# Cross attention's output projection in three products of 16-bit halves, and scatters sent between the pieces of the weight split

### What is the reference?

```python
def _L0_xattn_ref(query, key, value, in_proj_weight, in_proj_bias, out_proj_weight, out_proj_bias, lambda_q1, ...):
    # B, T, D = 32, 112, 256; S = 375 context positions; H, hd, sd = 16, 16, 8
    q = query @ qw.T + qb;  k = key @ kw.T + kb;  v = value @ vw.T + vb      # split in 16 heads of 16
    q1, q2 = (q[..., :sd], q[..., sd:]);  k1, k2 = (k[..., :sd], k[..., sd:])
    a1 = softmax(einsum('bhtd,bhsd->bhts', q1, k1) * SCALING)
    a2 = softmax(einsum('bhtd,bhsd->bhts', q2, k2) * SCALING)
    lam = exp(dot(lambda_q1, lambda_k1)) - exp(dot(lambda_q2, lambda_k2)) + LAMBDA_INIT
    attn_output = einsum('bhts,bhsd->bhtd', a1 - lam * a2, v) * (1.0 - LAMBDA_INIT)
    attn_output = attn_output.transpose(0, 2, 1, 3).reshape(B, T, D)
    return attn_output @ out_proj_weight.T + out_proj_bias                  # the product of the change

x = _layernorm(x + _L0_attn_ref(x, ...))
x = _layernorm(x + _L0_xattn_ref(x, ctx_1024, ctx_1024, ...))
x = _layernorm(x + _L0_ffn_ref(x, ...))    # 8 experts of width 1024, two per token
```

### Which lines change?

The 128 x 256 output weights are split once into a 16-bit high part (ScalarE) and the 16-bit rest (VectorE). The transposed heads are copied to 16 bits by ScalarE, and VectorE subtracts that copy from the PSUM bank to get the 16-bit rest; the bank counts as read after VectorE's subtraction. The projection is six 16-bit products (for each of the two halves of the width: high x high, high x rest, rest x high) in place of two in float32. The four indirect DMAs that scatter a pair of batches were issued ahead of the weight split; now one follows each of its three pieces, and the fourth comes after the store of the halves.

```diff
@@ -724,7 +724,10 @@
         recip = ph.sb("recip", [T, nb, UNITS], F32)
         prod = ph.sb("prod", [T, nb, 8 * DH], F32)
         heads = ph.sb("heads", [T, nb, D], F32)
-        heads_t = ph.sb("heads_t", [128, nb, KD, T], F32)
+        w_out_hi = ph.sb("w_out_hi", [128, KD, D], F16)
+        w_out_lo = ph.sb("w_out_lo", [128, KD, D], F16)
+        heads_hi = ph.sb("heads_hi", [128, nb, KD, T], F16)
+        heads_lo = ph.sb("heads_lo", [128, nb, KD, T], F16)
         x_in = ph.sb("x_in", [T, nb, D], F32)
         x_bias = ph.sb("x_bias", [T, nb, D], F32)
         r = ph.sb("r", [T, nb, D], F32)
@@ -802,6 +805,7 @@
                                 "slots_ready", "scattered"))
         table_ops, pad_ready, padding_ready, padded, w_first = (ph.sem(s) for s in (
             "table_ops", "pad_ready", "padding_ready", "padded", "w_first"))
+        w_out_hi_ready, w_out_ready, heads_hi_ready = (ph.sem(s) for s in ("w_out_hi_ready", "w_out_ready", "heads_hi_ready"))
         x_stored, pad_first, first_loaded = (ph.sem(s) for s in ("x_stored", "pad_first", "first_loaded"))
         pieces = 3
         piece = CUT // pieces
@@ -910,13 +914,15 @@
                 pool.wait_ge(power_ready, 3)
                 pool.wait_ge(consts_loaded, 16 * consts)
 
-                def scatter(n, b):
-                    wait(pool, slots_ready, n + 1)
-                    for k in range(2):
+                def scatter(n, ready, at):
+
+                    if at < 2 * len(ready):
+                        b, k = ready[at // 2], at % 2
+                        wait(pool, slots_ready, n + 1)
                         pool.indirect_dma_start(routed[:, :], bass.IndirectOffsetOnAxis(ap=slot_i[:, k, b:b + 1], axis=0),
                                                 rows[:, b, :], None).then_inc(scattered, 16)
 
-                def split_weights(b):
+                def split_weights(b, group, ready):
                     wait(pool, ew_loaded, 16 * (b + 1))
                     wait(pool, ew_stored, 16 * b)
                     for i in range(pieces):
@@ -930,6 +936,7 @@
                         wait(pool, ew_hi_ready, n)
                         pool.tensor_tensor(ew_half[:, 1, cols], ew_big[:, cols], ew_half[:, 0, cols],
                                            ALU.subtract).then_inc(ew_ready, 1)
+                        scatter(group, ready, i)
                     wait(pool, ew_ready, pieces * (b + 1))
                     pool.dma_start(w_halves[b], ew_half[:]).then_inc(ew_stored, 16)
 
@@ -951,10 +958,10 @@
                         wait(pool, small_ready, 4 * b + 3)
                         pool.tensor_tensor(small[:, p, 3:4], small[:, p, 2:3], power[:, 2:3], ALU.mult).then_inc(small_ready, 1)
                     n, ready = batches_to_scatter(c)
-                    for b in ready:
-                        scatter(n, b)
                     if on(c + 2):
-                        split_weights(c + 2)
+                        split_weights(c + 2, n, ready)
+                    for at in range(pieces if on(c + 2) else 0, 4):
+                        scatter(n, ready, at)
                 pool.wait_ge(ew_stored, 16 * B)
                 pool.wait_ge(scattered, 32 * B)
 
@@ -974,8 +981,8 @@
                         nc.scalar.activation(neg_mx[:, p, h], bank[0:16, 0:T], ACT.Copy, scale=-1.0).then_inc(read[name], 1)
                     elif name == "heads":
                         wait(act, full["proj"], b - nb + 1)
-                        nc.scalar.activation(heads_t[:, p], bank[:, 0:KD * T].rearrange("p (k t) -> p k t", k=KD),
-                                             ACT.Copy).then_inc(read[name], 1)
+                        nc.scalar.activation(heads_hi[:, p], bank[:, 0:KD * T].rearrange("p (k t) -> p k t", k=KD),
+                                             ACT.Copy).then_inc(heads_hi_ready, 1)
                     elif name == "turn":
                         wait(act, full["score"], b - nb + 1)
                         nc.scalar.activation(y_t[:, p], bank[:, 0:KD * T].rearrange("p (k t) -> p k t", k=KD),
@@ -1003,6 +1010,7 @@
                         if (c, e) == LAMBDA_AT[1]:
                             wait(act, lam_ready, 2)
                             nc.scalar.activation(lam[:, 2:4], lam[:, 0:2], ACT.Exp).then_inc(lam_ready, 1)
+                            nc.scalar.activation(w_out_hi[:], w_out[:], ACT.Copy).then_inc(w_out_hi_ready, 1)
                         for name in ("turn", "row1", "score", "heads", "row0"):
                             at, lag = READ_AT[name]
                             if at == e and on(c + lag):
@@ -1039,6 +1047,8 @@
                     nc.vector.tensor_scalar(coef[:, 1:2], coef[:, 1:2], 1.0 / (1.0 - LAMBDA_INIT), lam[:, 5:6],
                                             ALU.mult, ALU.mult).then_inc(consts_ready, 1)
                     dve.wait_ge(consts_ready, 1)
+                    dve.wait_ge(w_out_hi_ready, 1)
+                    nc.vector.tensor_tensor(w_out_lo[:], w_out[:], w_out_hi[:], ALU.subtract).then_inc(w_out_ready, 1)
 
                 def normalise(b, h):
                     p = b % nb
@@ -1180,6 +1190,11 @@
                             at, lag = READ_AT[f"out{h}"]
                             if at == e and on(c + lag):
                                 normalise(c + lag, h)
+                        if e == READ_AT["heads"][0] and on(c - 1):
+                            b = c - 1
+                            wait(dve, heads_hi_ready, b + 1)
+                            nc.vector.tensor_tensor(heads_lo[:, b % nb], bank[:, 0:KD * T].rearrange("p (k t) -> p k t", k=KD),
+                                                    heads_hi[:, b % nb], ALU.subtract).then_inc(read["heads"], 1)
                         if e == READ_AT["proj"][0] and on(c - 1):
                             b = c - 1
                             p = b % nb
@@ -1336,10 +1351,11 @@
                             last = nc.tensor.transpose(bank[:, k * T:(k + 1) * T], heads[:, p, 128 * k:128 * k + 128], ident[0:T, 0:T])
                     elif name == "proj":
                         if b == 0:
-                            wait(pe, consts_loaded, 16 * consts)
+                            wait(pe, w_out_ready, 1)
                         wait(pe, read["heads"], b + 1)
-                        for k in range(KD):
-                            last = nc.tensor.matmul(bank[0:T, 0:D], heads_t[:, p, k], w_out[:, k, :], start=k == 0, stop=k == KD - 1)
+                        terms = [(k, ht, wt) for k in range(KD) for ht, wt in ((heads_hi, w_out_hi), (heads_hi, w_out_lo), (heads_lo, w_out_hi))]
+                        for at, (k, ht, wt) in enumerate(terms):
+                            last = nc.tensor.matmul(bank[0:T, 0:D], ht[:, p, k], wt[:, k, :], start=at == 0, stop=at == len(terms) - 1)
                     elif name == "turn":
                         wait(pe, y_ready, b + 1)
                         for k in range(KD):
```

### Where does the old version spend its time?

The page is one execution under the profiler, slowest core; times in us unless marked ns, Lnnn a source line. Parts: engine busy times, 40 slices in busy tenths (PEclk is TensorE's granted clock), DMA queues, the critical chain, the costliest instruction groups (busy, mean ns, idle before and its releaser), DMA issues. The chain is left out here.

```text
span 1744.4 us, 46425 instructions
## 1 busy us (share of the span) xinstructions
PE 1569.2 (90%) x17664; PEld 1193.2 (68%) x17664; DVE 1124.1 (64%) x2617; ACT 904.4 (52%) x2175; POOL 755.1 (43%) x916
## 2 busy tenths in 40 slices
PE   4899999996999999899999999948999999999991
PEld 2577777774466666566666656527898898898891
DVE  5566666663888888778787898743444444444443
ACT  2344544444467766666566666623444444444444
POOL 6334434431676556776487658631212212212112
PEclk9999999997799999999899999968999999999996
DMA  6766666653565554555365556357767767767745
GB/s 177 195 189 188 188 191 190 183 154 69 161 158 154 155 147 110 158 147 151 120 166 143 147 143 165 103 159 253 277 219 257 275 219 261 276 214 265 275 133 178
DMA packets 205510, 318.93 MB, mean 183 GB/s; under 512 B 61001, under 2 KB 174057, under 8 KB 205289
## 3 DMA queue, kind: packets, MB, share of 16 engines
q1 hardware_dynamic: 182696, 248.71, 47.2%
q0 software_dynamic: 21504, 66.19, 12.8%
q10 hardware_dynamic: 1088, 1.07, 0.2%
HBM read 224.52 MB, written 91.03 MB: 181 GB/s over the span
## 5 line engine op out<-in xcount | busy, mean ns | idle before, releaser
L1174 DVE TENSOR_REDUCE cross_mx<-cross_bank_max 112x2 f32<-112x750 f32 x512 | 462.4, 933 | 116.6 <-PE cross_bank_max L1289 114.0
L992 ACT ACTIVATE cross_probs<-cross_bank_score 125x448 f32<-125x448 f32 x768 | 409.3, 543 | 235.3 <-PE cross_bank_score L1279 231.6
L1279 PE MATMUL cross_bank_score<-cqst,ckst 97*125 97x448 f16 x768 | 286.8, 375 | 13.0 <-issue 9.5
L1464 POOL DMA_INDIRECT acc<-experts_y,experts_dest_i x64 | 99.3, 1551 | 440.4 <-ACT experts_y L1501 370.6
L1541 DVE TENSOR_TENSOR experts_hid<-experts_bank_h,experts_gated 128x256 f32<-128x256 f32 (+1 forms) x288 | 113.6, 394 | 259.4 <-ACT experts_gated L1490 256.3
L1289 PE MATMUL cross_bank_max<-ckst,cqst 96*112 96x375 f16 x1024 | 260.8, 337 | 15.9 <-DVE cross_mx L1174 9.0
L1573 PE MATMUL experts_bank_h<-experts_x_hi,experts_w_more 128*128 128x256 f16 (+1 forms) x1536 | 234.0, 264 | 0.0
L1305 PE MATMUL cross_bank_out<-cross_probs,cross_val 125*32 125x112 f32 x6144 | 204.1, 266 | 0.1
L1573 PE MATMUL experts_bank_h<-experts_x_lo,experts_w_more 128*128 128x256 f16 (+1 forms) x768 | 196.3, 264 | 0.0
L1490 ACT ACTIVATE experts_gated<-experts_bank_h 128x256 f32<-128x256 f32 (+1 forms) x288 | 103.4, 359 | 165.1 <-PE experts_bank_h L1573 160.9
L1305 PEld LDWEIGHTS cross_bank_out<-cross_probs,cross_val 125*32 125x32 f32 x6144 | 140.9, 111 | 68.8 <-issue 50.2
(11 more groups left out here) (241 smaller groups left out, 3137.1 us busy)
## 6 DMA issues: line engine op xcount, KB each, us to landing
experts_w_more<-w_halves SPq DMA_DIRECT2D x24, 3072.0 KB, 12.2
w<-w_halves SPq DMA_DIRECT2D x12, 3072.0 KB, 12.6
cross_ew<-in_experts POOLq DMA_DIRECT2D x32, 768.0 KB, 6.2
w_halves<-cross_ew_half POOLq DMA_DIRECT2D x32, 768.0 KB, 6.4
ckst<-cross_k SPq DMA_DIRECT2D x96, 187.5 KB
cross_v<-front_v SPq DMA_DIRECT2D x24, 531.2 KB
cross_val<-cross_v SPq DMA_DIRECT2D x32, 398.4 KB
front_src<-in_ctx_t SPq DMA_DIRECT2D x24, 500.0 KB, 8.8
```

What stands on the lines that cost most here:

```text
L992: nc.scalar.activation(probs[:, e % PROBS], bank_score[e % 2][0:SC, 0:4 * T], ACT.Exp, scale=CROSS_SCALE).then_inc(probs_ready, 1)
L1174: nc.vector.tensor_reduce(mx[:, b % nb, 2 * n:2 * n + 2], bank_max[n % 2][0:T, :, 0:S], AX.X, ALU.max).then_inc(max_read, 1)
L1279: nc.tensor.matmul(bank_score[e % 2][0:SC, 0:pair_w], kst[:, p, g, k * SC:(k + 1) * SC], qst[:, p, g, :], start=True, stop=True).then_inc( ...
```

### How long did it take before?

| what | value |
|---|---|
| time, three runs | 1747.85 us median, 1745.09 to 1752.5 |
| profiled execution: its own time, its span | 1746.16 us, 1744.4 us |
| busy over the span: PE, DVE, ACT, POOL | 1569.2, 1124.1, 904.4, 755.1 us |
| 860 to 920 us, in the cross stage: PE, DVE, ACT, POOL busy | 58.31, 49.72, 41.61, 45.43 us |
| VectorE's reductions of the maxima (L1174), 512 | 462.4 us, 933 ns each |
| ScalarE's exponentials (L992), 768 | 409.3 us, 543 ns each |
| scores (L1279), maxima (L1289) on PE | 286.8, 260.8 us |
| granted TensorE clock, mean | 0.958 |

### What was expected?

It took TensorE to set the pace, busy 58.31 of 60 us in one stretch of the cross stage. 1747.9 - 8.6 + 10, less a third of the stall given back, made about 1746 us, range 1736 to 1761.

### What happened to the run time?

Change in run time: +0.98%.

| | before | after |
|---|---|---|
| time, median of 12 runs | 1745.67 us (1729.56 to 1753.82) | 1762.82 us (1752.24 to 1766.32) |
| span of the profiled execution | 1744.4 us | 1769.3 us |
| cross stage, first scores of batch 0 to those of batch 31 | 672.6 us | 693.4 us |
| mean granted clock | 0.958 | 0.948 |

The ratio is 1.0098, with a 95% interval of 1.0069 to 1.0126: slower by about 17 us. The profiled execution of after took 1771.13 us, more than the median, so its totals overstate the difference. Three executions of the experiments took over 3000 us (one with the scatters moved alone, two with VectorE's subtraction left out); the ratios leave them out, the medians do not. The difference lies in the cross stage: before and behind it the two traces are within 4 us and 1 us of each other.

What follows compares the result with a forecast made beforehand.

Steps and rivals of the forecast that it cites:

- The moved scatters stay on GpSimd, which has slack, so I give them nothing: Scatter DMAs moved between the weight pieces on GpSimd: claimed to cost nothing, no term in the sum.
- Six products take 0.65 to 0.7 us instead of 0.95, 0.27 us per batch, 8.6 us in all: Output projection on TensorE's in-order stream: six 16-bit products save about 0.27 us per batch, 8.6 us over 32.
- The bank held by VectorE's subtraction costs about 10 us, a third given back: Shared bank before the row0 transpose: its weights start 0.3 us later, about 10 us over 32 batches, a third given back.
- its one line of reasoning for a slower end: Batches that also route: subtraction 0.5 us later still, stall 0.8 us, 17 us in all, 1765 us; slower 0.28.

### Why was the prediction wrong: the moved scatters cost 14 us, and it gave them nothing?

The kernel became 1% slower, 1762.82 us against 1745.67, where 1746 was predicted with an upper bound of 1761. The main cause is the place of the scatters, not the projection: they shift GpSimd's 768 KB store of the weight halves beside a small transfer that the next batch waits for. With the scatters put back ahead of the weight split, and the 16-bit projection kept, the ratio to before is 0.9987 (0.9971 to 1.0004); with the scatters moved alone and the float32 projection kept it is 1.0080 (1.0049 to 1.0112), about 14 us.

**"The moved scatters stay on GpSimd, which has slack, so I give them nothing": this step failed.** GpSimd does have slack (busy 45.4 of 60 us in a stretch of the cross stage before), but it also issues two transfers of 768 KB per batch, the load of the next weights and the store of the halves. Four scatters ahead of the split had kept these late in the batch, in most batches that scatter: 1.0 us ahead of and 1.8 us behind SyncE's transfer of the row0 maxima, 3.5 KB, which the next batch's first scores need (the row0 transfer). With the scatters between the pieces, the load goes 3.4 us ahead of that transfer and the store 0.3 us behind. It then lands after 7.9 us instead of 5.5 (batch 28), and 6.5 us is all the time there is. TensorE waits 1.0 to 2.3 us at the start of most batches that scatter. The sum of the stalls at the first scores is 17.3 us after and 14.3 with the scatters moved alone, against 9.5 in the trace before and 0.7 to 5.5 in four others with the scatters ahead of the split. It is 2.7 us with the whole change in place but the store issued later, which brings the ratio back to 0.9994 (0.9969 to 1.0019). That the loss disappears with the store's place alone in GpSimd's program is the strongest evidence. It isn't a perfectly clean cut, since GpSimd's next split then waits for a later store and the load moves too.

The Trainium skill, page "DMA: Bandwidth & Descriptors", section "Queues, rings and completion order", says that each DMA engine takes turns between the queues it has work for, a packet at a time. No trace here shows the single turns. What they show is that the same 3.5 KB from SyncE's queue took 1.6 us to land where neither GpSimd nor SyncE had issued a large transfer for 7 us, and 7.9 us where GpSimd had issued its load 3.4 us ahead and its store 0.3 us behind. What decides within half a microsecond isn't settled: with the store held to 0.57 us behind the row in the kernel before, and the load 5.6 us ahead, the row landed after 3.7 us and nothing was lost (ratio 0.9991, 0.9964 to 1.0018), so a store near the row is not enough to make it late. Late were the rows whose load went 2.5 to 4.6 us ahead and whose store was issued no later than 0.5 us behind them: 36 of 38 such batches in eight traces stalled, against 1 of 10 with the same load and a later store.

**"Six products take 0.65 to 0.7 us instead of 0.95, 0.27 us per batch, 8.6 us in all": right.** They hold TensorE 0.70 us. With the scatters put back and VectorE's subtraction left out (so the 16-bit rest of the heads does not enter the output), a batch without a stall is 20.40 us instead of 20.66, 32 x 0.26 = 8.3 us, and the ratio is 0.9960 (0.9936 to 0.9983), about 7 us. The page "FP8 and Floating Point Precision" of the Trainium skill, section "TensorE Precision Notes", gives true float32 four passes. An estimate from that, with one pass for each 16-bit product, is eight passes against six, 25% less. The measured 0.95 and 0.70 us are 26% apart, so the trace agrees.

**"The bank held by VectorE's subtraction costs about 10 us, a third given back": right in kind, too large.** The weights of the transpose that needs the bank are loaded 0.3 us later, as predicted (0.84 us behind the start of ScalarE's copy instead of 0.57). The transpose itself starts only 0.12 us later (0.85 instead of 0.73), since before the change its weights had waited for TensorE's score and maxima products anyway. So a batch grows by 0.11 us (20.51 against 20.40), 32 x 0.11 = 3.5 us, against some 7 predicted; in timed runs, with the scatters put back in both, the subtraction costs 4.7 us, with intervals that overlap a little. Nothing is given back later, as the prediction had it: the delay was smaller from the start. In its one line of reasoning for a slower end, the batches that also route were to bring this stall to 0.8 us each and the time to 1765 us; the waits for this subtraction that the profile names came to 4.1 us over 540 us, so that 1765 lies near the measured time is luck.

**The clock.** In the profiled execution after, two of the batches in which the kernel also works out the routing, 10 and 30, ran at a mean granted clock of 0.76 and 0.81 and were 5 us longer each than before, at 1.00. Batch 10 isn't the change's doing: in six of eight traces it ran at 0.76 to 0.82 and took 27.8 to 29.2 us, also in the kernel before with only the store held back. Batch 30 was that long in this one execution alone. Over the timed executions the granted clock does go with the time: its mean is 0.953 for the whole change and 0.956 with the scatters moved alone, but 0.959 to 0.961 with the scatters put back, with the store later, and for the kernel before. So part of the 17 us may come through the clock; whether the stalls bring it down, and how much it costs, stays open.

### What carries over to other kernels?

An engine with slack can still be the wrong place to move work, if it issues large transfers: what it does between them decides when they start, and beside whose small, urgent transfer. Before moving work on such an engine, list for one period when each DMA is issued and when the next consumer of the smallest one needs it; a margin of 0.5 us (here 6.5 us of room against a landing after 6) will not survive a shift of 1.5 to 2.4 us. When "issue" grows ahead of one instruction, look for the DMA semaphore among its waits, and add issue time and landing time.

### What was not expected of the hardware?

- A 3.5 KB transfer from SyncE's queue landed between 1.6 and 8.9 us after its issue. It took 1.6 us where no large transfer had been issued for 7 us.
- With a 768 KB load 2.5 to 4.6 us ahead, a 768 KB store issued up to 0.5 us behind it still made it late (median 7.8 us over 38 batches), and one issued 0.6 to 2.5 us behind mostly did not (5.5 us over 10). SyncE needs 0.51 us to issue the small transfer.
- The same batch ran at different granted clocks in single executions: batch 10, which also routes, took 24.2 us at 1.00 in two traces and 27.8 to 29.2 us at 0.76 to 0.82 in the six others.
